# Graph attention on one core: the attended product ahead of the score product in each TensorE slot

**Profile.** One profiled execution on the slowest core, in us unless ns is written; L12 is line 12 of the kernel. 1 busy time (PEld: TensorE's weight loads), 2 busy tenths in 40 slices (PEclk: granted clock), 3 DMA queues, 4 the chain that ended last, 5 costly groups with the idle time before them and its releaser, 6 DMA issues.

```text
span 4240.2 us, 105762 instructions
## 1 busy us (share of the span) xinstructions
PE 4194.0 (99%) x36304; PEld 4145.6 (98%) x36304; DVE 4179.0 (99%) x8667; ACT 3735.7 (88%) x5314; POOL 3416.2 (81%) x2532
## 2 busy tenths in 40 slices
PE   8999989999999999999999999999999999999999
PEld 7999978999999999999999999999999999999999
DVE  8999988999999999999999999999999999999999
ACT  7999989888888888888888888888888888888887
POOL 2222229998888899988888899988888999888887
PEclk9999989999999999999999999999999999999999
DMA  2222231000000020000000010000000100000001
GB/s 74 85 87 84 87 116 36 0 0 0 0 0 0 0 79 0 0 0 0 0 0 0 25 54 0 0 0 0 0 0 0 40 0 0 0 0 0 0 0 40
DMA packets 87708, 85.55 MB, mean 20 GB/s; under 512 B 4721, under 2 KB 87537, under 8 KB 87665
## 3 DMA queue, kind: packets, MB, share of 16 engines
q1 hardware_dynamic: 87664, 85.08, 6.3%
HBM read 51.51 MB, written 33.55 MB: 20 GB/s over the span
## 4 chain that ended last, share of the span: by engine, by line
PE 86%; DVE 9%; issue 4%; ACT 1%; DVEq 1%; DMA 0%; SPq 0%; ACTq 0%
PE ps L538 62%; PE ps L557 20%; DVE x_sb L825 3%; PE ps L570 3%; DVE x_sb L851 2%; DVE xn L869 1%; DVE g_st L890 1%; DVE x_st L882 1%; PE ps L486 1%; ACT state L650 0%; DVE nmx L849 0%; PE ps L520 0%; DVE sd L857 0%; DVE neg_mx L825 0%; DVE rcp L836 0%
## 5 line engine op out<-in xcount | busy, mean ns | idle before, releaser
L391 POOL TENSOR_TENSOR state<-state,th 128x1024 f32<-128x1024 f32 x936 | 2235.3, 2410 | 8.0 <-ACT th L698 8.0
L538 PE MATMUL ps<-w_hi,g_hi 128*128 128x256 f32 x7680 | 2208.3, 288 | 0.0
L538 PE MATMUL ps<-w_lo,g_hi 128*128 128x256 f32 x7680 | 2126.2, 277 | 0.0
L538 PE MATMUL ps<-w_hi,g_lo 128*128 128x256 f32 x7680 | 2124.3, 277 | 0.0
L921 DVE SCALAR_TENSOR_TENSOR state<-ps,rstd,c_bc 128x256 f32<-128x256 f32 x3712 | 1539.0, 476 | 0.0
L538 PEld LDWEIGHTS ps<-w_lo,g_hi 128*128 128x128 f32 x7680 | 1447.9, 189 | 0.0
L538 PEld LDWEIGHTS ps<-w_hi,g_hi 128*128 128x128 f32 x7680 | 1443.2, 188 | 0.0
L538 PEld LDWEIGHTS ps<-w_hi,g_lo 128*128 128x128 f32 x7680 | 1442.6, 188 | 0.0
L680 ACT ACTIVATE g_hi<-ps 128x1024 fp32r<-128x1024 f32 x960 | 989.9, 1031 | 443.0 <-PE ps L557 440.4
L911 DVE BATCH_NORM_STATS2 st<-state 128x6 f32<-128x512 f32 x1920 | 1277.8, 709 | 6.4 <-ACT state L685 6.4
L557 PE MATMUL ps<-ident,state 128*128 128x128 f32 x7680 | 998.2, 273 | 14.8 <-ACT state L685 14.8
(11 more groups left out here) (88 smaller groups left out, 2537.7 us busy)
## 6 DMA issues: line engine op xcount, KB each, us to landing
xn<-in_x SPq DMA_DIRECT2D x128, 256.0 KB, 2.6
x_scratch<-xn SPq DMA_DIRECT2D x64, 256.0 KB, 2.2
x_sb<-x_scratch SPq DMA_DIRECT2D x32, 512.0 KB, 7.8
out<-x_sb SPq DMA_DIRECT2D x32, 512.0 KB, 2.9
gw<-in_L_gnn_W SPq DMA_DIRECT2D x1, 256.0 KB, 2.8
xn<-in_L_gnn_a SPq DMA_DIRECT2D x1, 256.0 KB, 4.8
xn<-in_adj SPq DMA_DIRECT2D x1, 256.0 KB, 5.0
w_raw<-in_L_ffn_W SPq DMA_DIRECT2D x1, 256.0 KB, 4.4
```

The source lines that it names most:

```text
L391: nc.gpsimd.tensor_tensor(state[:, j], rows, th[:, j % TR], ALU.add).then_inc(f_u, 1)
L538: last = nc.tensor.matmul(ps[:, q + t // 2, t % 2 * C:(t % 2 + 1) * C], g[:, r, t, c], w[:, c], start=(c == 0 and n == 0), stop=(c == CB - ...
```

**Starting point.**

| | us |
|---|---|
| median of 3 runs | 4241.84 (4236.8 to 4242.8) |
| the profiled execution, its own time | 4242.13 |
| span of its profile | 4240.2 |
| first and last masking of scores (line 825) start at | 26.2 and 608.4 |
| from 300 to 400 us: busy TensorE, VectorE, ScalarE | 100.00, 98.37, 98.20 of 100 |
| granted TensorE clock in that stretch | 1.00 |

**Reference program.**

```python
# attention, for each of 64 graphs of 256 nodes, 256 features, 4 heads of 64
Wh = (layernorm(x) @ W).reshape(64, 256, 4, 64)
e = s_src[:, :, None, :] + s_dst[:, None, :, :]     # two dot products of Wh with a
e = where(e > 0, e, 0.2 * e); e = where(adj != 0, e, -inf)
alpha = nan_to_num(softmax(e, axis=2))
x = x + elu(einsum('bijh,bjhd->bihd', alpha, Wh))
# then, 30 times, on all rows
h = h + 0.01 * tanh(h); h = h * sigmoid(h)
h = layernorm(h, ln_w, ln_b); h = h @ W.T + b
```

**Modification.** In each slot of TensorE the block of `live(3)` (the attended product of half j-3) now stands ahead of the block of `live(-1)` (the scores of half j+1). Nothing within the blocks changes, and no other engine's list does.

```diff
                     last.then_inc(s_te, 1)
-                if live(-1):
-
-                    s = j + 1
-                    g, i = s // NB, s % NB
-                    r = g % 2
-                    pe.wait_ge(s_rh, k * GBODY + g + 1)
-                    freed(pe, s_ttr, k * HBODY + s)
-                    for h in range(HEADS):
-                        last = nc.tensor.matmul(ps_e[:, h // 2, (h % 2) * N:(h % 2 + 1) * N],
-                                                lr[:, r, i * P:(i + 1) * P], rh[:, r, h],
-                                                start=True, stop=True)
-                    last.then_inc(s_e, 1)
                 if live(3):
 
                     s = j - 3
...
                     last.then_inc(s_o, 1)
+                if live(-1):
+
+                    s = j + 1
+                    g, i = s // NB, s % NB
+                    r = g % 2
+                    pe.wait_ge(s_rh, k * GBODY + g + 1)
+                    freed(pe, s_ttr, k * HBODY + s)
+                    for h in range(HEADS):
+                        last = nc.tensor.matmul(ps_e[:, h // 2, (h % 2) * N:(h % 2 + 1) * N],
+                                                lr[:, r, i * P:(i + 1) * P], rh[:, r, h],
+                                                start=True, stop=True)
+                    last.then_inc(s_e, 1)
```

More of the change, by code:

```diff
@@ L465, in slot @@
                     last.then_inc(s_te, 1)
+                if live(3):
+                    s = j - 3
+                    r, i, g4 = s % 2, s % NB, (s // NB) % GBODY
+                    pe.wait_ge(s_et, k * HBODY + s + 1)
+                    freed(pe, s_att, k * HBODY + s)
+                    for h in range(HEADS):
+                        for jb in range(NB):
+                            last = nc.tensor.matmul(ps_o[:, h], ets[:, r, h, jb], wh[:, g4, jb, h],
+                                                    start=(jb == 0), stop=(jb == NB - 1))
+                    last.then_inc(s_o, 1)
                 if live(-1):
```

**Outcome.** Run time went up by 1.8%.

| | before | after |
|---|---|---|
| median, us | 4239.78 (4236.8 to 4242.8) | 4312.97 (4311.9 to 4319.36) |
| span of the profiled execution, us | 4240.2 | 4310.9 |
| first and last masking of scores start at, us | 26.2 and 608.4 | 25.7 and 683.4 |
| TensorE transposes of the scan stage, first and last start, us | 638.2 and 4226.2 | 708.8 and 4296.9 |

The kernel became slower: the ratio is 1.0179, with a 95% interval of 1.0166 to 1.0191, or 73 us by the medians. Each column has four runs, so the median before differs a little from that of the three runs above; the experiments have further runs of the kernel before beside them, with medians of 4238.64 and 4237.74 us. The scan stage takes 3588.0 us before and 3588.1 us after, so nothing happened there. From the first to the last masking the attention stage went from 582.2 to 657.7 us, which is 75.5 us more.

What follows compares the result with a forecast made beforehand. VectorE was taken to set the attention stage's pace, 9.19 us per two slots; the closed loop's terms sum to 10.1 to 10.3, 0.9 to 1.1 more, over some 62 pairs 56 to 68 us: 4302 us, range 4280 to 4319.

Steps and rivals of the forecast that it cites:

- the whole series: In each attention slot: scores, masking, scaling, attended product and next scores, one after another.
- The handover from the score product to the masking: Loop term between TensorE's scores and VectorE's masking, shown alone by no row, estimated at 0.1 to 0.3 us.
- The score loads: First term of the two-slot loop, on TensorE from the start of the scores in one slot, 0.54 us.
- the other terms: Rest of the two-slot loop: preparation and transposes 3.09, next scores 0.74, masking and scaling 2.06, handover back 0.12 us.
- 62 steady pairs: Of the attention stage's 64 pairs of slots, some 62 steady, each paying 0.9 to 1.1 us more.
- The forecast way to the other side: In the attention stage, VectorE's queue keeps covering the later scores, about 4238 us; within 0.2% had chance 0.05.
- The rival reading: Set up for the experiments: each attention slot pays for its own late scores, whatever buffers there are; costs add to 73 us.

**Why the prediction was right in direction and mechanism, and where its sum was off.**

The main cause of the 73 us is a loop that the change closed. It runs from the score product on TensorE through masking and scaling on VectorE to the attended product and the next score product on TensorE, because the attended product has a single PSUM buffer and now stands ahead of the scores. One turn of it takes 10.33 us per two slots, where VectorE's own list took 9.19. What shows it: with two such buffers (and eight columns of the projection left out in both orders) the changed order cost 13.4 us over the old order, instead of 73; with one buffer and the scaling ahead of the masking on VectorE it cost 18.5.

- Forecast: VectorE sets the pace before, at 9.19 us per two slots, and the change takes its scores away in time. It held. VectorE's waits for scores went from 3 (3.5 us) to 72 (65.1 us), and its busy share in a steady stretch fell from 98 to 88%.
- Forecast: the attended product must wait for the scaling of the previous one, a wait that the scores filled before. The prediction says that each slot holds the whole series, but its sum counts masking and scaling once in two slots. The sum was right: 64 of the 128 attended products wait, up to 1.6 us each, so one in every two slots.
- Forecast: the loop adds 0.9 to 1.1 us per two slots, 10.1 to 10.3 us in all. A turn measured 10.33, 1.14 more, so the middle of that estimate was 0.12 too small. The handover from the score product to the masking, estimated at 0.1 to 0.3, measured 0.23, and was right. The term that was mis-sized is the attended product: it was put at 1.73 both times, read from the step to the work that followed it before, and the steps to the scores measured 1.78 and 1.79. The score loads, put at 0.54, took 0.48 up to the next group and gave that back in part; the other terms were each short by 0.03 or less.
- Forecast: 62 steady pairs. The masking of the first to the last half graph spans 582.2 / 9.19 = 63.4 of them, and each paid: 1.14 x 63.4 = 72 us against the 56 to 68 forecast.
- Not forecast: a second loop, nearly as long. It has the same wait and the same late scores, but closes through VectorE's own list instead of TensorE's. With the order changed in odd slots alone it stood by itself, at 10.17 us per two slots. So even without the loop that was forecast most of the time would have been lost.
- Not forecast: the granted TensorE clock falls to half for a few microseconds, three times between 60 and 600 us, and one such turn took 11.99 us instead of 10.39. That is about 5 us.
- Not forecast: the end of the stage, from the last masking to the scan stage, took 25.4 us instead of 29.8. This follows the granted clock and not the order of the work: in the old order with two buffers it took 23.3 us too. This and the clock dips nearly cancel, by chance, so the time, 4312.97 us, came out above 4302 by about the size of the first two misses, and inside 4280 to 4319.
- The forecast way to the other side was that VectorE's work keeps covering the later scores, for 4238 us. Without the loop that is nearly what happens: two buffers gave 4249 us, though the scores stood behind the attended product there too. It failed because the single buffer closes the loop, which adds 1.14 us per two slots that no queue of work can cover.
- The rival reading, that each slot pays for its own late scores, fell. With the order changed in even slots alone the kernel lost 37.3 us, in odd slots alone 58.7 us, and in both 73, not 96. The longest loops of the three take 9.78, 10.17 and 10.33 us per two slots, and in each kernel the longest one sets the pace.

What a second buffer leaves, 13.4 us, is put down to a looser loop through the score rows that VectorE writes for TensorE's transposes, 9.38 us per two slots. This was read from the trace and not isolated by a run. It would account for the 9.7 us by which the attention stage is longer there; 2.0 us lie ahead of the stage.

**What to carry to other kernels.**

Before two blocks on one engine trade places, list what each waits for and what each releases. If the block put in front waits for a buffer that another engine frees only after it has used the output of the block put behind, the two engines run in turn instead of side by side, though both have room in their lists. Sum such a loop term by term from the trace, each group by the step to the next group's start, with the handover between engines as a term of its own: here that gave 10.2 us for 10.33 measured. Then look for other ways around through the same wait, as the engine that waits has a list of its own to finish: here such a way took 10.17 us. Removing one loop exposes the next one, so a cut should be priced against the next longest loop and not against zero.

**What the runs showed of the hardware.**

In the changed kernel the granted clock fell for short times in the steady part, which it did not in the kernel before. Busy time in the changed kernel; columns: stretch, sum, PE, PEld, DVE, ACT, POOL, granted clock, DMA share, GB/s:

```profile
310.00:320.00 10.00, 8.77 (x71) 8.18 (x71) 8.87 (x31) 8.83 (x21) 2.31 (x7) 1.00 0.23 73
320.00:330.00 10.00, 10.00 (x68) 9.04 (x68) 7.33 (x22) 7.19 (x17) 2.31 (x7) 0.83 0.17 59
```

And two records of the same group of eight weight loads, in one turn and in the next:

```profile
312.08 1.64 PEld L520 LDWEIGHTS ps<-gw,xn 128*128 128x128 f32 x8
...
322.83 2.94 PEld L520 LDWEIGHTS ps<-gw,xn 128*128 128x128 f32 x8
```

The granted clock was 1.00 (2.4 GHz) up to 320 us and 0.83 on average in the next 10 us, as it stood at half (1.2 GHz) for part of them. TensorE had been busy 88% of the time, with an idle stretch of about 1.4 us ahead of every second attended product, the last of them, of 1.44 us, ending at 319.77. The same happened in the 10 us from 110 and from 510 us and nowhere else between 60 and 600 us, though the pattern of work is the same throughout. With the order changed in even slots alone TensorE was 95% busy in steady stretches and every 10 us from 100 to 600 us stood at 1.00; in odd slots alone, with idle stretches of 1.2 to 1.4 us, four of them fell to 0.83 to 0.85. So idle stretches of that size come with some of the dips, while most turns with the same stretch stay at 1.00, and what picks the moment stays open.

At the end of the stage the difference goes the other way. The attended product of 16 matmuls near the end, in the kernel before and then in the changed one:

```profile
614.12 3.53 PEld L486 LDWEIGHTS ps<-state 128*128 128x128 f32 x16
```

```profile
687.37 1.86 PEld L474 LDWEIGHTS ps<-state 128*128 128x128 f32 x16 [0.22 <-issue]
```

The kernel before ran from 610 to 620 us at a granted clock of 0.50, the changed one from 685 to 695 us at 0.96. The length of the end goes with this clock: from the last masking to the scan stage it took 29.8 us at a mean of 0.59 before and 25.4 us at 0.70 in the changed kernel. The change of order does not decide it, as with two buffers the old order took 23.3 us at 0.75 and the changed order 23.3 us at 0.74.
